# A state-space block with a mixture of experts: the low part of xn from TensorE, router steps a state later, loop 0 rearranged

## The diff under test

The low part of `xn` was a VectorE subtraction from the PSUM bank. Now TensorE transposes `xn` a second time into bank 0, adds minus the high part by a product with the negated identity, and ScalarE copies the bank to `xlo`. The router's VectorE steps move from states 6 and 7 to 7 and 8, its exponential from 6 to 7. The down products of quarters 2 and 3 move ahead. In body 0 the statistics' sums move from ahead of the first product to after state 1, GpSimd's inverse deviation to after the product of state 4, `z_shift` to state 2; two of three convolutions' silu and z's silu move ahead of the decay of state 4, the third to state 4; `HIGH_AT` moves one state ahead.

```diff
-    HIGH_AT = {6: (0,), 7: (1,)}
+    HIGH_AT = {5: (0,), 6: (1,)}
-    FFN_BANKS = {"xnt": 0, "sc": 2, "g0": 0, "g1": 1, "g2": 2, ...
+    FFN_BANKS = {"xnt": 0, "xrest": 0, "sc": 2, "g0": 0, "g1": 1, "g2": 2, ...
 # GpSimd, body
                     if n + LEAD < NS:
                         state_input(b, n + LEAD)
+                        if not ffn and n == 0:
+                            z_inv_std()
 # GpSimd, ahead of body 0
-            z_inv_std()
             for n in range(FIRST, LEAD):
                 state_input(0, n)
 # ScalarE
+            def xn_low(b):
+
+                k = bank_of("xrest", b)
+                act.wait_ge(w_full[k], nth("xrest", b) + 1)
+                act.activation(xlo.rearrange("p c l -> p (c l)"), wb[k][:, :], ACT.Copy).then_inc(w_read[k], 1)
 # ScalarE, body
                 for n in range(NS):
+                    if not ffn and n == 0:
+                        act.preload_act_table_set(SILU_SET)
+                        for k in range(1, B - 1):
+                            conv_silu(k)
+                        z_silu(0)
+                        act.preload_act_table_set(EXP_SET)
                     lead = DLEAD if ffn else len(first_banks)
                     if n + lead < NS:
                         decay(b, n + lead)
...
-                    if not ffn and n == 2:
+                    if not ffn and n == 4:
                         act.preload_act_table_set(SILU_SET)
-                        for k in range(1, B):
-                            conv_silu(k)
-                        z_silu(0)
+                        conv_silu(B - 1)
                         act.preload_act_table_set(EXP_SET)
+                    if not ffn and n == 14:
+                        act.activation(minus_ident[:, :], ident, ACT.Copy, scale=-1.0).then_inc(minus_ready, 1)
                     if ffn and n == 4:
                         xn_high(b - 1)
-                    if ffn and n == 6:
+                    if ffn and n == 5:
+                        xn_low(b - 1)
+                    if ffn and n == 7:
                         router_exp(b - 1)
 # VectorE
-            def xn_low(b):
-                k = bank_of("xnt", b)
-                dve.wait_ge(xhi_ready, b + 1)
-                dve.tensor_tensor(xlo.rearrange("p c l -> p (c l)"), wb[k][:, :], xhi.rearrange("p c l -> p (c l)").bitcast(fp32), ALU.subtract).then_inc(w_read[k], 1)
 # VectorE, body
                         if n == 1:
+                            z_sums()
+                        if n == 2:
                             z_shift()
-                    if ffn and n == 5:
-                        xn_low(b - 1)
-                    if ffn and n == 6:
+                    if ffn and n == 7:
                         k = bank_of("sc", b - 1)
                         dve.wait_ge(w_full[k], nth("sc", b - 1) + 1)
                         router_max(b - 1, wb[k])
                         router_ranks(b - 1, wb[k])
-                    if ffn and n == 7:
+                    if ffn and n == 8:
                         k = bank_of("sc", b - 1)
                         router_weights(b - 1, wb[k], w_read[k])
 # VectorE, ahead of body 0
             z_rows(B, B * TC)
-            z_sums()
 # TensorE
+            def rest_of_xn(b):
+
+                k = bank_of("xrest", b)
+                if b == 0:
+                    pe.wait_ge(minus_ready, 1)
+                pe.wait_ge(w_read[k], nth("xrest", b))
+                for c in range(EC):
+                    for t in range(TC):
+                        o = c * L + t * P
+                        pe.matmul(wb[k][:, o:o + P], xn[:, t, c * P:(c + 1) * P], ident,
+                                  start=(c == 0 and t == 0), stop=False, is_transpose=True)
+                pe.matmul(wb[k][:, :], minus_ident[:, :], xhi.rearrange("p c l -> p (c l)"), start=False, stop=True)\
+                  .then_inc(w_full[k], 1)
 # TensorE, body
+                        if n == TLAG and b >= 2:
+                            downs_of(b - 2, 2)
                         if n == TLAG and b > 0:
                             skip_term(b)
...
                     if b >= 2 and n == 2:
-                        downs_of(b - 2, 2)
+                        downs_of(b - 2, 3)
                     if not ffn and n == 2:
                         in_proj_of(3)
-                        for k in range(1, B):
+                        for k in range(1, B - 1):
                             x_proj(k)
+                    if not ffn and n == 5:
+                        x_proj(B - 1)
-                    if b >= 2 and n == 4:
-                        downs_of(b - 2, 3)
+                    if ffn and n == 4:
+                        rest_of_xn(b - 1)
```

More of the change, by code:

```diff
@@ L69, in pool_before @@
         return NS * b + n - dve_before(b, n)
-    FFN_BANKS = {"xnt": 0, "sc": 2, "g0": 0, "g1": 1, "g2": 2, "g3": 0, "u0": 1, "u1": 2, "u2": 0, "u3": 1,
+    FFN_BANKS = {"xnt": 0, "xrest": 0, "sc": 2, "g0": 0, "g1": 1, "g2": 2, "g3": 0, "u0": 1, "u1": 2, "u2": 0, "u3": 1,
                  "t0": 2, "t1": 0, "zt": 2, "t2": 0, "ob": 1, "t3": 2}
@@ L152, in mamba_moe_program @@
         warm = sb("warm", [P, P])
+        minus_ident = sb("minus_ident", [P, P], fp32r)
         bc_hbm = [nc.dram_tensor(f"bc_hbm{b}", (DT0, L), fp32).ap() for b in range(B)]
@@ L211, in mamba_moe_program @@
         gs_ready, hid_ready, hidt_ready = sem("gs_ready"), sem("hid_ready"), sem("hidt_ready")
+        minus_ready = sem("minus_ready")
         fve_ready, fshift_ready, eps_ready = sem("fve_ready"), sem("fshift_ready"), sem("eps_ready")
@@ L522, in xn_high @@
                 act.wait_ge(w_full[k], nth("xnt", b) + 1)
-                act.activation(xhi.rearrange("p c l -> p (c l)"), wb[k][:, :], ACT.Copy).then_inc(xhi_ready, 1)
+                act.activation(xhi.rearrange("p c l -> p (c l)"), wb[k][:, :], ACT.Copy).then_inc(w_read[k], 1)
+            def xn_low(b):
+                k = bank_of("xrest", b)
+                act.wait_ge(w_full[k], nth("xrest", b) + 1)
+                act.activation(xlo.rearrange("p c l -> p (c l)"), wb[k][:, :], ACT.Copy).then_inc(w_read[k], 1)
             def router_exp(b):
@@ L895, in _ @@
             for t in range(TC):
-                dve.wait_ge(xhi_ready, last_b + t + 1)
+                dve.wait_ge(xhi_ready, t + 1)
                 dve.tensor_tensor(xlo[:, :, t * P:(t + 1) * P], halves(tail_xn[t][:, 0:EC * P]),
@@ L1031, in router @@
                     pe.wait_ge(wlo_ready, 1)
-                pe.wait_ge(w_read[bank_of("xnt", b)], nth("xnt", b) + 1)
+                pe.wait_ge(w_read[bank_of("xrest", b)], nth("xrest", b) + 1)
                 pe.wait_ge(w_read[k], nth("sc", b))
```

## The computation

```python
u = silu(conv(in_proj @ ctx) + conv_b)
dt, Bm, Cm = split(x_proj @ u);  delta = softplus(dt_proj @ dt + b)
state = state * exp(delta * A) + (delta * u) * B_t ;  y_t = sum_n state * C_t
x = x + tanh(g_xattn) * (y + D * u) * silu(layernorm(x))
xn = layernorm(x)
w = top2(softmax(xn @ router)), normalised
x = x + tanh(g_ffn) * sum_e w_e * down_e(silu(gate_e(xn)) * up_e(xn))
```

## Baseline

| | us |
|---|---|
| median of 3 (193.98 to 194.47) | 194.28 |
| the profiled execution | 194.77 |
| its span | 192.6 |
| TensorE matmul busy | 159.1 |
| VectorE busy | 151.8 |
| GpSimd busy | 133.3 |
| ScalarE busy | 118.6 |
| one exponential of a half state (L481, x96) | 0.464 |
| one scan of a state (L670) | 1.205 to 1.223 |
| chain of waits: TensorE, VectorE, ScalarE, GpSimd | 34%, 28%, 16%, 10% |

### Profiler output for the unedited kernel

How to read it: one execution, slowest core, us unless ns; L and a number is a source line. 1 busy time by engine, 2 the same in 40 slices (tenths; PEclk the granted TensorE clock), 3 DMA queues, 4 the chain that set the end, 5 groups by cost and what they waited for, 6 DMA issues and landing times.

```text
span 192.6 us, 2779 instructions
## 1 busy us (share of the span) xinstructions
PE 159.1 (83%) x904; PEld 133.3 (69%) x904; DVE 151.8 (79%) x300; ACT 118.6 (62%) x241; POOL 133.3 (69%) x127
## 2 busy tenths in 40 slices
PE   7689959497607986997589889987896999989994
PEld 7658856376407965886478668866775888778883
DVE  0589994997999799899978889999699897364411
ACT  3359479989695548955855597594739942361320
POOL 1164798499996999994999999999999730200000
PEclk9999999855965799999999999999999999999999
DMA  5912999289865004410502560000010000010000
GB/s 156 310 44 104 367 442 412 110 334 429 339 219 216 3 0 204 187 49 17 201 0 80 196 218 0 2 2 3 0 54 0 3 0 0 0 54 0 3 22 32
DMA packets 6797, 23.18 MB, mean 120 GB/s; under 512 B 1144, under 2 KB 4096, under 8 KB 4736
## 3 DMA queue, kind: packets, MB, share of 16 engines
q1 hardware_dynamic: 5168, 21.69, 29.1%
q10 hardware_dynamic: 1616, 1.33, 2.2%
HBM read 21.84 MB, written 1.18 MB: 119 GB/s over the span
## 4 chain that ended last, share of the span: by engine, by line
PE 34%; DVE 28%; ACT 16%; POOL 10%; issue 8%; DMA 3%; DVEq 0%; SPq 0%; POOLq 0%
PE wb L1074 7%; PE yb L958 6%; POOL dbu L356 4%; DVE hps L670 4%; POOL ch L366 4%; PE wb L1013 4%; ACT dab L481 4%; DVE conv_h L670 3%; PE wb L1015 3%; PE wb L1014 3%; DVE raw_gs L807 3%; DVE ch L702 3%; DMA conv_h<-in_conv_w_t 3%; DVE dab L680 3%; ACT L582 2%
## 5 line engine op out<-in xcount | busy, mean ns | idle before, releaser
L356 POOL TENSOR_TENSOR dbu<-du,b_rows 128x512 f32<-128x512 f32 x62 | 78.0, 1280 | 2.6 <-DMA b_rows<-bc_hbm 2.3
L481 ACT ACTIVATE dab<-delta,a_neg 128x255 f32<-128x255 f32 x96 | 41.0, 464 | 27.8 <-DVE conv_h L670 15.9
L958 PE MATMUL yb<-consts_sb,ch 128*128 128x128 f32 x256 | 39.9, 293 | 5.7 <-DVE ch L702 4.5
L958 PEld LDWEIGHTS yb<-consts_sb,ch 128*128 128x128 f32 x256 | 33.0, 151 | 12.5 <-DVE ch L702 5.7
L366 POOL TENSOR_TENSOR ch<-conv_h,c_rows 128x512 f32<-128x512 f32 x25 | 32.1, 1283 | 5.3 <-PE yb L958 2.9
L670 DVE TENSOR_TENSOR_SCAN conv_h<-dab,dbu 128x512 f32<-128x512 f32 x25 | 29.8, 1205 | 0.0
L670 DVE TENSOR_TENSOR_SCAN hps<-dab,dbu 128x512 f32<-128x512 f32 x23 | 28.1, 1223 | 1.8 <-ACT dab L481 0.5
L1013 PE MATMUL wb<-whi,ctx_hi 128*128 128x512 f32 x56 | 24.1, 430 | 4.1 <-ACT raw_gs L534 3.4
L1074 PE MATMUL wb<-down_sb,raw_gs 128*128 128x256 f32 x112 | 26.3, 380 | 0.3 <-DVE raw_gs L807 0.3
L1074 PEld LDWEIGHTS wb<-down_sb,raw_gs 128*128 128x128 f32 x112 | 20.3, 190 | 2.8 <-DVE raw_gs L807 0.5
L1015 PE MATMUL wb<-whi,ctx_lo 128*128 128x512 f32 x56 | 22.0, 393 | 0.0
(11 more groups left out here) (150 smaller groups left out, 267.3 us busy)
## 6 DMA issues: line engine op xcount, KB each, us to landing
b_rows<-bc_hbm SPq DMA_DIRECT2D x7, 1024.0 KB, 5.0
c_rows<-bc_hbm SPq DMA_DIRECT2D x7, 1024.0 KB, 4.7
raw_gs<-in_w_gate_up SPq DMA_DIRECT2D x1, 2048.0 KB, 12.7
x_sb<-in_x ACTq DMA_DIRECT2D x1, 1024.0 KB, 8.4
down_sb<-in_w_down SPq DMA_DIRECT2D x1, 1024.0 KB, 16.5
out<-x_sb SPq DMA_DIRECT2D x3, 256.0 KB, 2.1
conv_h<-in_conv_w_t SPq DMA_DIRECT2D x1, 512.0 KB, 5.4
b_rows<-bc_hbm SPq DMA_DIRECT2D x1, 512.0 KB, 7.1
```

The lines of the kernel that those rows point to most:

```text
L356: gp.tensor_tensor(halves(dbu[:, g % RING, :]), du[:, b % 2, :, :], row_of(b_rows, b, n), ALU.mult)\
L481: last = act.activation(dst[:, c, 1:L], delta[:, b, c, 1:L], ACT.Exp, scale=a_neg[:, c, n:n + 1])
L958: return pe.matmul(yb[:, o:o + P], src[:, c, t * P:(t + 1) * P], ident, start=start, stop=stop, is_transpose=True)
```

## Timing with the edit

Change in run time: +2.2%.

| | before | after |
|---|---|---|
| median, us | 194.38 (193.98 to 194.69, 4 executions) | 198.88 (197.74 to 199.19, 4 executions) |
| ratio after / before | | 1.0222, 95% interval 1.0176 to 1.0268 |
| the profiled execution, its span, us | 194.77, 192.6 | 198.67, 196.9 |
| TensorE matmul, VectorE busy, us | 159.1, 151.8 | 162.3, 150.5 |
| ScalarE, GpSimd busy, us | 118.6, 133.3 | 122.9, 132.8 |

The change makes the kernel 4.5 us slower, 3.4 to 5.2 us by the interval (0.0176 and 0.0268 times 194.38). Busy time hardly tells why: VectorE did 1.3 us less, ScalarE 4.3 us more and was idle for 38% of the span all the same.

A forecast was written before the change was run, and what follows sets the result against it. Bound by VectorE's scans in loop 0, except where ScalarE's table changes starve it, later by full GpSimd and ScalarE's silu burst; 194.28 + 2.4 - 1.2 = 195.5 us, range 193.3 to 197.6.

The forecast's parts named there:

- Loop 0, forecast 2.4 us lost: Loop 0: late inverse deviations hold up VectorE and z's silu, scan of state 4 4.7 us later; net some 2.4 us lost.
- the terms as written: Loop 0, scan of state 4: 26.7 + 1.1 (z's silu) + 1.3 (table) + 0.9 (exponentials), given as about 30.1 us.
- Loops 1 to 3, forecast 1.2 us gained: Later loops: VectorE loses a 0.69 us subtraction and 1.62 us wait; gains of 0.5, 0.2 and 0.5 us.
- hardly sooner: Later loops: ScalarE's silu burst, begun at 110.03 before, waits for the third gate quarter and begins hardly sooner.
- The rival: Loop 0's scans recover their delay in second-half waits, VectorE keeps most of 2.3 us in last loop: about 192.5; faster 0.25.

## Afterwards

### Why the prediction was right in its direction and wrong in its size

The direction was right: slower was forecast, and the kernel is slower. The size was not: 195.5 us forecast, at most 197.6, 198.88 measured.

**The main cause of the measured outcome is the order on GpSimd in loop 0**: it makes the inverse deviations behind the product of state 4, which waits for rows by DMA. With that one line moved ahead the changed kernel took 196.06 us instead of 198.88, so 2.8 of the 4.5 us are gone; with all the statistics of loop 0 put back it took 194.67. The forecast had this cause. What it had wrong was mainly the sign of loops 1 to 3: of the 3.4 us that it missed, about 2.5 are there (1.2 us gained forecast, 1.3 lost with loop 0 put back) and 0.9 in loop 0 (2.4 forecast, 3.3 measured).

**Loop 0, forecast 2.4 us lost: right in its mechanism, too small.** With loop 0 put back alone the kernel took 195.59 us, so loop 0's arrangement costs 3.3 us; in the traces loop 0 lost 2.76 us, or 3.49 counted from ScalarE's first softplus. The inverse deviations were expected at 26.3 us and stood at 25.37; the scan of state 4 was expected at 30.1 (the terms as written add up to 30.0, and the net loss to 2.3) and stood at 29.97. Part of that closeness is luck. The trace's head was 0.73 us early, so counted from the softplus that scan came 5.3 us later than before and not 4.7. And VectorE's shift from the deviations, for which 0.4 us were allowed, took 1.23 us, which used up what the early deviations had won. Not in the forecast was the gap behind the softplus burst, 2.12 us against 1.44 before, which I had left as it was. The sentence of the Trainium skill, page "Perfetto Trace Analysis", section "Tensor Engine Instruction (MATMUL, LD_WEIGHTS)", that "ACT/DVE/GPSIMD are strict FIFO" agrees with the trace: the deviations' input was there at 20.98, the engine idle until 22.48, and it began them only at 23.72, behind the product.

**Loops 1 to 3, forecast 1.2 us gained: this step failed.** The forecast was that VectorE, rid of a 0.69 us subtraction and of 1.62 us of waiting, would give 0.5, 0.2 and 0.5 us back. A loop is counted here from one gating of y on VectorE to the next. In the changed kernel's trace the loops took 0.08 us less, 0.47 more and 1.07 more: 1.46 us lost. With loop 0 put back they took 0.50, 0.47 and 0.46 us more, and the kernel 1.3 us more by medians. What sets the length of loops 2 and 3 is when ScalarE gets to the table load of its silu burst. The forecast named that burst as the limit, but saw it "hardly sooner", where it came later. Each loop grew by what its load came later, within 0.03 us:

| | load behind the gating, loop 2, us | loop 2, us | load, loop 3 | loop 3 |
|---|---|---|---|---|
| before | 15.84 | 35.44 | 15.86 | 32.69 |
| changed | 16.31 | 35.91 | 16.93 | 33.76 |
| changed, router at its old states | 16.17 | 35.74 | 16.18 | 32.99 |
| before, router a state later | 17.11 | 36.69 | 17.68 | 34.51 |

Three things moved it.

- VectorE's wait did not go, it moved. The scores depend on the same high part at the same place, and now on a second transpose, a product and ScalarE's copy after it. VectorE waits 1.43 us for the scores in loop 2, a scan later than before, instead of 1.62 us ahead of its subtraction. With the router at its old states and the new low part it waits 2.56 us, against 2.31 us of wait and subtraction before (1.62 + 0.69), and loops 2 and 3 each took 0.30 us longer than before.
- The later weights were seen, and that they leave "hardly" any gain, but not that they make a loss. ScalarE's table load waits 2.3 us for the third gate quarter, and VectorE's first hidden product 2.1 us for the up quarter, where it had waited 0.6. With the router put back the load waits for nothing and loop 2 is 0.17 us shorter. The kernel took 197.74 us against 198.88, but of this 1.1 us the traces give only some 0.3 to the router's place; 0.6 was a fall of the clock in loop 3, and 0.3 stood in loop 0, whose code is the same in both.
- In loop 3 the granted clock of TensorE was 0.74 between 140 and 146 us. The loop took 33.76 us; in four other traces with the same loop 3 and a full clock there it took 33.13 to 33.16. So this cost 0.6 us in the traced execution. Nothing in the forecast stood for that.

That TensorE's extra transposes and product cost nothing by themselves was not tried alone; the 0.30 us a loop holds them, the copy and the moved down products together.

The rival, that loop 0 would make up its delay in the waits behind it, came at most in small part: the delay of 2.76 us at the first gating was 2.68 at the second. Set against the kernel with loop 0 put back, loop 1 was 0.58 us shorter behind the changed loop 0. But loop 1 took between 36.82 and 37.85 us in five traces with the same loop 1, and why was not isolated.

### What to carry to other kernels

Before moving a small step behind a large one on an in-order engine, look at what the large one waits for: here 1.65 us of work behind a product of 1.28 us that waits for a DMA (1.64 us in this trace, 0.42 in another with the same order) held up two other engines, and ahead of it the same work falls largely into the idle time (2.8 us of the kernel's 4.5 us loss gone). Where a wait is taken from an engine, follow the value, not the engine: if the same chain still ends in that engine's next input, the wait comes back there. And a step that makes a value can free a bank as well; price the consumer of the bank too. Where one event in each round sets the round's length, as the table load does here, forecast that event and not the busy time that an engine is rid of.

### What the runs showed of the hardware that was not expected

The granted clock of TensorE fell in the middle of loop 3 in the changed kernel, where before and with the router put back it was full. Busy time by stretch (window us, PE, PEld, DVE, ACT, POOL, PEclk, DMA share, GB/s), changed kernel:

```profile
136.00:140.00 4.00, 2.73 (x18) 2.07 (x16) 4.00 (x5) 3.04 (x7) 3.76 (x7) 1.00 0.00 0
140.00:146.00 6.00, 5.43 (x26) 4.44 (x27) 4.45 (x11) 3.76 (x11) 6.00 (x6) 0.74 0.13 44
```

and with the router put back:

```profile
136.00:140.00 4.00, 2.62 (x18) 1.96 (x16) 4.00 (x5) 3.16 (x7) 3.77 (x7) 1.00 0.00 0
140.00:146.00 6.00, 5.55 (x34) 4.63 (x35) 3.34 (x11) 2.98 (x9) 6.00 (x6) 1.00 0.13 44
```

Part of the second stretch ran at the lower level, 1.2 instead of 2.4 GHz: a product of 128x512 took 0.63 us there instead of 0.39 us (changed kernel, both):

```profile
143.36 0.63 PE L1039 MATMUL wb<-wlo,ctx_hi 128*128 128x512 f32 x1
...
146.54 0.39 PE L1039 MATMUL wb<-wlo,ctx_hi 128*128 128x512 f32 x1
```

TensorE had been busy for 2.73 of 4 us before it, with waits of 0.91 and 0.69 us for ScalarE; the other run had 2.62 of 4 us, with waits of 0.90 and 0.69 us, and kept the full clock. So idle time ahead of it alone doesn't tell when it falls, and what brought it was not isolated.

A small VectorE instruction ended with GpSimd's product beside it. In all eight traces (before, after, and the six variants) the layer norm's shift of 128x8 overlapped one GpSimd product of 128x512 and ended 0.01 to 0.03 us behind it; so it took 0.42 to 0.51 us where it began late in the product, 0.76 and 1.08 us where it began earlier in it, and 1.23 us where it began 0.07 us behind its start. That the shift waited for GpSimd fits this but was not tried alone. With the change GpSimd's next product starts as soon as the deviations are made, just ahead of the shift, and the 1.23 us stand in the chain that holds up ScalarE.

A change of ScalarE's table took 1.28 us and nothing more: the load at 27.77 ended at 29.05 and the exponentials began at 29.07. The Trainium skill, page "ScalarE: Activation LUTs", section "What ACT_TABLE_LOAD costs", gives 1283 ns for the load, which agrees, and about 1380 ns for a drain with it, which these rows do not show; the measurement decides.
